# A message-passing kernel: coefficient products in pairs, eight gather buffers, node rows loaded from ScalarE's queue, and half of the residual added by TensorE

### Which function is being tuned?

```python
i, j = (edge_index[0], edge_index[1])
summand = _tensor_product(x[i], edge_attr, [w0, w1, w2, w3, w4])
out = jax.ops.segment_sum(summand, j, num_segments=x.shape[0])
return out / float(np.sqrt(NUM_NEIGHBORS))
...
x = _layernorm(x + _L0_gnn_ref(x, edge_index, edge_attr_9, ...), axis=-1)
```

### Which lines change?

- The five coefficient tiles lie in four PSUM banks as two pairs. Tile 2 is made and multiplied alone, tiles 0 and 1 and tiles 3 and 4 as pairs, with one VectorE instruction of 128x1024 for a pair. The semaphores count three steps a block where they counted five.
- To free a bank, `m_ps` and `xt_ps` are one bank. TensorE waits until ScalarE has copied one content before it writes the other.
- On TensorE a slot begins with the weight matmuls, followed by tiles 3 and 4, the transposes back, the node work, and the next block's transposes and tiles 2, 0 and 1. On ScalarE the copy of `m_ps` comes after the first three tiles of the normalisation.
- TensorE adds the nodes' rows to tiles 0 to 3 of each node block with a matmul by the identity that the sums then accumulate on, and ScalarE copies these four tiles to `ha_y`; VectorE's add covers tiles 4 to 7.
- ScalarE's queue issues the load of the nodes' rows, after that copy. SyncE reads the window positions for two blocks at a time.
- The gather has eight buffers (four before). The normalised rows lie over the tables of the prologue's search.

```diff
--- before.py
+++ after.py
@@ -29,7 +29,8 @@
 WINS = 4
-PE_TILES = 0
+XB = 8
+PE_TILES = 4
 STORED = 1
@@ -114,9 +115,9 @@
         prev = sb("prev", [P, 1])
-        edges = sb("edges", [P, NB, NO])
-        upto = sb("upto", [P, NB, NO])
-        sel = sb("sel", [P, NB, NO])
+        search = sb("search_on", [P, max(3 * NB * NO, WINS * OT * P)])
+        edges, upto, sel = (search[:, i * NB * NO:(i + 1) * NB * NO].rearrange("p (b o) -> p b o", b=NB)
+                            for i in range(3))
         cut = sb("cut", [P, NB])
@@ -133,7 +134,7 @@
         idx = sb("idx", [P, WINS, QT], I32)
-        xg = sb("xg", [P, WINS, QT, P])
+        xg = sb("xg", [P, XB, QT, P])
         ht = sb("ht", [P, WINS * QE], BF16)
@@ -145,7 +146,7 @@
         y = ha_y[:, 0:WINS * OT * P].rearrange("p (w j f) -> p w j f", w=WINS, j=OT)
-        on = sb("on", [P, WINS, OT, P])
+        on = search[:, 0:WINS * OT * P].rearrange("p (w j d) -> p w j d", w=WINS, j=OT)
         st = sb("st", [P, 2, OT, 6])
@@ -155,10 +156,10 @@
         nmr = sb("nmr", [P, 2, OT])
+        c_ps = [ps(f"c_ps{i}", [P, 2, QE]) for i in range(2)]
+        mt_ps = ps("mt_ps", [P, QE])
         xt_ps = ps("xt_ps", [P, QE])
-        c_ps = [ps(f"c_ps{i}", [P, QE]) for i in range(3)]
-        mt_ps = ps("mt_ps", [P, QE])
-        m_ps = ps("m_ps", [P, QE])
+        m_ps = xt_ps
         agg_ps = ps("agg_ps", [P, OT, P])
@@ -195,7 +196,7 @@
         s_lod = sem("s_lod")
-        s_xg = [sem(f"s_xg{i}") for i in range(WINS)]
+        s_xg = [sem(f"s_xg{i}") for i in range(XB)]
         s_ht = [sem(f"s_ht{i}") for i in range(2)]
@@ -288,7 +289,7 @@
             k, r, first = t // AR, t % AR, t % WINS
-            need(sp, s_coef, 5 * (t - 3) + 5 if t >= WINS else 0)
+            need(sp, s_coef, 3 * (t - 3) + 3 if t >= WINS else 0)
             piece = next(i for i, cols in enumerate(PIECES) if (k + 1) * QE <= cols.stop)
@@ -488,10 +489,10 @@
         def pool_gather(pool, q):
-            b = q % WINS
+            b = q % XB
             if q == 0:
                 pool.wait_ge(s_src, 16)
-            need(pool, s_xt, q + 1 - WINS)
+            need(pool, s_xt, q + 1 - XB)
             if q == E_FULL:
@@ -512,14 +513,15 @@
                                         ALU.subtract).then_inc(s_dl, 1)
-            if q + 3 < NQ:
-                pool_gather(pool, q + 3)
+            if q + XB - 1 < NQ:
+                pool_gather(pool, q + XB - 1)
         def pe_transpose(pe, q0, s):
-            b = s % WINS
-            pe.wait_ge(s_xg[b], turns(q0, s, 16 * QT, WINS))
+            b = (q0 + s) % XB
+            pe.wait_ge(s_xg[b], 16 * QT * ((q0 + s) // XB + 1))
             need(pe, s_xtc, q0 + s)
+            need(pe, s_mc, q0 + s - 2)
             for t in range(QT):
@@ -527,15 +529,18 @@
         def pe_coef(pe, q0, s, blocks):
-            for c in blocks:
-                if c == 2 and (s % WINS) % 2 == 0:
-
-                    m = (q0 + s) // 2
-                    pe.wait_ge(s_ht[m % 2], 16 * (m // 2 + 1) + (16 * (2 * PARTS - 1) if m % 2 == 0 else 0))
-
-                need(pe, s_prod, 5 * (q0 + s) + (-1, 0, -4, 2, 3)[c])
-                nc.tensor.matmul(c_ps[c % 3][:, :], gsel_sb[:, c * P:(c + 1) * P],
-                                 ht[:, s % WINS * QE:(s % WINS + 1) * QE], start=True, stop=True).then_inc(s_coef, 1)
+            q, h = q0 + s, side(s)
+            if blocks[0] == 2 and (s % WINS) % 2 == 0:
+
+                m = q // 2
+                pe.wait_ge(s_ht[m % 2], 16 * (m // 2 + 1) + (16 * (2 * PARTS - 1) if m % 2 == 0 else 0))
+
+            need(pe, s_prod, 3 * q + {2: -1, 0: 0, 3: 1}[blocks[0]])
+            pair = c_ps[1 - h if blocks[0] == 0 else h]
+            for i, c in enumerate(blocks):
+                last = nc.tensor.matmul(pair[:, i, :], gsel_sb[:, c * P:(c + 1) * P],
+                                        ht[:, s % WINS * QE:(s % WINS + 1) * QE], start=True, stop=True)
+            last.then_inc(s_coef, 1)
         def pe_aggregate(pe, o):
@@ -563,27 +568,20 @@
             for j in range(0, PE_TILES, OT // 2):
-                nc.tensor.matmul(agg_ps[:, j:j + OT // 2, :], ident, xn[:, xo + j:xo + j + OT // 2, :], start=True,
-                                 stop=True, skip_group_check=True)
+                end = min(j + OT // 2, PE_TILES)
+                nc.tensor.matmul(agg_ps[:, j:end, :], ident, xn[:, xo + j:xo + end, :], start=True, stop=True,
+                                 skip_group_check=True)
         def pe_slot(pe, q0, s, at, nodes):
             q = q0 + s
             h = side(s)
             node = nodes and exists(at, s - LAG, NO)
             if at + s == 0:
-                pe_coef(pe, 0, 0, (2, 0, 1))
-            if exists(at, s - 2, NQ):
-
-                pe.wait_ge(s_mtc, q - 1)
-                need(pe, s_mc, q - 2)
-                for t in range(QT):
-                    last = nc.tensor.transpose(m_ps[:, t * P:(t + 1) * P], mts[:, t * P:(t + 1) * P], perm)
-                last.then_inc(s_m, 1)
-            if node and PE_TILES:
-                pe_add_x(pe, q - LAG)
+                pe_coef(pe, 0, 0, (2,))
+                pe_coef(pe, 0, 0, (0, 1))
             if exists(at, s - 1, NQ):
-                pe.wait_ge(s_prod, 5 * q)
+                pe.wait_ge(s_prod, 3 * q)
                 need(pe, s_mtc, q - 1)
@@ -593,13 +591,24 @@
                 last.then_inc(s_mt, 1)
-            if node:
-                pe_aggregate(pe, q - LAG)
             if exists(at, s, NQ):
                 pe_coef(pe, q0, s, (3, 4))
+            if exists(at, s - 2, NQ):
+
+                pe.wait_ge(s_mtc, q - 1)
+                need(pe, s_mc, q - 2)
+                pe.wait_ge(s_xtc, min(q + 1, NQ))
+                for t in range(QT):
+                    last = nc.tensor.transpose(m_ps[:, t * P:(t + 1) * P], mts[:, t * P:(t + 1) * P], perm)
+                last.then_inc(s_m, 1)
+            if node:
+                if PE_TILES:
+                    pe_add_x(pe, q - LAG)
+                pe_aggregate(pe, q - LAG)
             if exists(at, s + 1, NQ):
                 pe_transpose(pe, q0, s + 1)
-                pe_coef(pe, q0, s + 1, (2, 0, 1))
+                pe_coef(pe, q0, s + 1, (2,))
+                pe_coef(pe, q0, s + 1, (0, 1))
         def ln_stats(yt, sl, tiles):
@@ -668,13 +677,15 @@
             more, stats = nodes and exists(at, s - LAG + 1, NO), nodes and exists(at, s - LAG - 1, NO)
-            def product(c):
+            def product(c, n):
                 if c == 2:
                     dve.wait_ge(s_xtc, q + 1)
                     need(dve, s_mt, q - 1)
-                dve.wait_ge(s_coef, 5 * q + (2, 3, 1, 4, 5)[c])
-                v.tensor_tensor(prod[:, h, c, :], xts[:, h, :], c_ps[c % 3][:, :], ALU.mult).then_inc(s_prod, 1)
+                dve.wait_ge(s_coef, 3 * q + {2: 1, 0: 2, 3: 3}[c])
+                pair = c_ps[1 - h if c == 0 else h]
+                v.tensor_tensor(prod[:, h, c:c + n, :], xts[:, h, :].unsqueeze(1).to_broadcast([P, n, QE]),
+                                pair[:, 0:n, :], ALU.mult).then_inc(s_prod, 1)
             if stats:
@@ -685,16 +696,14 @@
                                     agg_ps[:, PE_TILES:OT, :], ALU.add).then_inc(s_yv, 1)
-            if edge:
-                product(2)
             if norm:
                 ln_scale(dve, o % 2, o - 2)
             if edge:
-                product(0)
+                product(2, 1)
             if norm:
                 ln_shift(dve, o % 2, o - 2)
             if edge:
-                product(1)
+                product(0, 2)
             if stats:
@@ -702,12 +711,10 @@
                 ln_stats(y[:, y1, :, :], p % 2, range(OT)).then_inc(s_st, 1)
-            if edge:
-                product(3)
             if stats:
                 ln_parts(dve, p % 2, p)
             if edge:
-                product(4)
+                product(3, 2)
             if stats:
@@ -727,7 +734,7 @@
         def act_transposed(act, q0, s):
-            need(act, s_prod, 5 * (q0 + s - 1))
+            need(act, s_prod, 3 * (q0 + s - 1))
             act.wait_ge(s_xt, q0 + s + 1)
@@ -742,6 +749,30 @@
                 ln_std(act, n2)
+            if nodes and exists(at, s - LAG - 1, NO) and PE_TILES:
+
+                p, y1 = o - 1, (o - 1) % WINS
+                need(act, s_norm, p - 3)
+                for j in range(0, PE_TILES, OT // 2):
+                    end = min(j + OT // 2, PE_TILES)
+                    act.wait_ge(s_agg, 2 * p + 1 + j // (OT // 2))
+                    last = nc.scalar.copy(y[:, y1, j:end, :], agg_ps[:, j:end, :])
+                last.then_inc(s_y, 1)
+            if nodes and exists(at, s - LAG + 2, NO):
+
+                xo = (o + 2) % WINS
+                if PE_TILES:
+                    need(act, s_agg, 2 * o - 2)
+                if PE_TILES < OT:
+                    need(act, s_yv, o - 1)
+                act.dma_start(xn[:, xo * OT:(xo + 1) * OT, :].rearrange("p j d -> p (j d)"),
```

(45 more changed lines are left out.)

### What does the profiler show before the change?

The page is one execution under the profiler, slowest core; times in us unless marked ns, Lnnn a source line. Parts: engine busy times, 40 slices in busy tenths (PEclk is TensorE's granted clock), DMA queues, the critical chain, the costliest instruction groups (busy, mean ns, idle before and its releaser), DMA issues.

```text
span 774.1 us, 20254 instructions
## 1 busy us (share of the span) xinstructions
PE 549.5 (71%) x5725; PEld 276.0 (36%) x5820; DVE 694.2 (90%) x2121; ACT 517.4 (67%) x1313; POOL 430.9 (56%) x502
## 2 busy tenths in 40 slices
PE   2788587777787767877777776877777787777431
PEld 1234243333443433433333343444333343433220
DVE  4599789989999999999899898999988999999863
ACT  1464477767777776777677675777767767766755
POOL 7675465656666656666646655666556656652000
PEclk9999899999999999999999998999999999999755
DMA  6258899999999999999999999999999999999884
GB/s 184 66 146 228 239 287 289 306 300 315 291 316 309 318 299 297 298 305 287 304 297 321 292 300 287 292 317 309 286 297 299 313 298 303 321 298 292 271 248 173
DMA packets 175151, 216.78 MB, mean 280 GB/s; under 512 B 25039, under 2 KB 129396, under 8 KB 175031
## 3 DMA queue, kind: packets, MB, share of 16 engines
q1 hardware_dynamic: 133814, 112.04, 52.1%
q10 hardware_dynamic: 28673, 77.64, 26.0%
q0 software_dynamic: 12544, 25.72, 13.7%
HBM read 134.82 MB, written 80.41 MB: 278 GB/s over the span
## 4 chain that ended last, share of the span: by engine, by line
DVE 26%; SPq 26%; DMA 22%; issue 13%; PE 6%; ACT 3%; another core or an unknown queue 2%; ACTq 0%; POOL 0%; DVEq 0%; POOLq 0%
SPq L803 21%; DVE prod L677 10%; DMA xn<-nodes_in 9%; DMA msg_scratch<-mrow 7%; DVE st L606 6%; DVE ha_y L686 5%; DMA ht<-harm_scratch 5%; SPq L793 3%; SPq L814 2%; PE c_ps L537 2%; ACT on L646 2%; PE agg_ps L382 2%; PE mt_ps L590 1%; PE mt_ps L593 1%
## 5 line engine op out<-in xcount | busy, mean ns | idle before, releaser
L499 POOL DMA_INDIRECT xg<-x,src_tab x392 | 407.5, 1039 | 146.0 <-issue 138.7
L646 ACT ACTIVATE on<-ha_y,nmr,rstd 128x128 f32<-128x128 f32 x784 | 322.1, 484 | 148.9 <-DVE nmr L636 116.8
L677 DVE TENSOR_TENSOR prod<-xts,c_ps 128x512 f32<-128x512 f32 x490 | 324.1, 667 | 23.8 <-remote 21.1
L537 PE MATMUL c_ps<-ht,gsel_sb 128*128 128x512 bf16 x395 | 143.6, 401 | 163.5 <-DMA ht<-harm_scratch 87.7
L606 DVE BATCH_NORM_STATS2 st<-ha_y 128x6 f32<-128x128 f32 x784 | 160.2, 274 | 0.0
L686 DVE TENSOR_TENSOR ha_y<-xn,agg_ps 128x1024 f32<-128x1024 f32 x98 | 118.7, 1211 | 18.1 <-DMA xn<-nodes_in 18.0
L552 PE MATMUL agg_ps<-win,mask 64*64 64x128 f32 x3136 | 112.8, 282 | 28.3 <-DVE ha_y L686 28.3
L552 PEld LDWEIGHTS agg_ps<-win,mask 64*64 64x64 f32 x3136 | 88.5, 137 | 113.0 <-issue 113.0
L537 PEld LDWEIGHTS c_ps<-ht,gsel_sb 128*128 128x128 bf16 x490 | 42.7, 98 | 234.1 <-DVE prod L677 112.5
L590 PE MATMUL mt_ps<-prod,w_sb 128*32 128x512 f32 x784 | 117.4, 674 | 1.0 <-DVE prod L677 1.0
L513 POOL TENSOR_TENSOR dloc<-win,node_base 128x8 f32<-128x8 f32 x98 | 20.0, 204 | 176.0 <-DMA win<-msg_scratch 161.4
(11 more groups left out here) (67 smaller groups left out, 220.3 us busy)
## 6 DMA issues: line engine op xcount, KB each, us to landing
win<-msg_scratch SPq DMA_DIRECT2D x784, 64.5 KB
xn<-nodes_in SPq DMA_DIRECT2D x98, 512.0 KB
out<-on ACTq DMA_DIRECT2D x98, 512.0 KB
msg_scratch<-mrow ACTq DMA_DIRECT2D x98, 258.0 KB
xg<-x,src_tab POOLq DMA_INDIRECT x392
ht<-harm_scratch SPq DMA_DIRECT2D x48, 60.0 KB
harm_scratch<-hp SPq DMA_DIRECT2D x6, 250.0 KB
harm_scratch<-hp SPq DMA_DIRECT2D x6, 200.0 KB
```

Of the source, the lines that this page charges most:

```text
L499: pool.indirect_dma_start(out=xg[:, b, t, :], out_offset=None, in_=x[:, :], in_offset=bass.IndirectOffsetOnAxis(ap=src_tab[:, c:c + 1], ax ...
L537: nc.tensor.matmul(c_ps[c % 3][:, :], gsel_sb[:, c * P:(c + 1) * P], ht[:, s % WINS * QE:(s % WINS + 1) * QE], start=True, stop=True).then ...
L646: last = nc.scalar.activation(ot[:, j, :], yt[:, j, :], ACT.Identity, bias=nmr[:, sl, j:j + 1], scale=rstd[:, sl, j:j + 1])
L677: v.tensor_tensor(prod[:, h, c, :], xts[:, h, :], c_ps[c % 3][:, :], ALU.mult).then_inc(s_prod, 1)
```

### How long did it take before?

| what | value |
|---|---|
| time, median of 3 runs | 775.57 us (773.11 to 776.35) |
| the profiled execution: its own time | 775.89 us |
| the profiled execution: span in the trace | 774.1 us |
| VectorE (DVE) busy | 694.2 us, 90% of the span |
| TensorE (PE) busy | 549.5 us, 71% |
| ScalarE (ACT) busy | 517.4 us, 67% |
| GpSimd (POOL) busy | 430.9 us, 56% |
| moved by DMA | 216.78 MB, mean 280 GB/s |

### What happened to the run time?

Faster: a run takes 5.7% less time than it did.

The changed kernel takes 731.31 us (median of 4 runs, 729.25 to 732.82), against 775.96 us (773.11 to 777.33) for the kernel before: a ratio of 0.943, with a 95% interval of 0.939 to 0.946. It is 44.6 us faster, where 11 were forecast. Of the experiment with half of VectorE's add left out three of the four runs were slow ones (782.83 to 783.55 us, over 1.5% above its fastest), and the time given is that of the fourth.

The account below looks back on a forecast made before the run. The prediction took the DMA share of 0.99 to bound the middle, leaving 6 us there; 3 us in the tail and 2 to 3 us in the prologue made about 11 us, so 764 us, range 744 to 779.

Parts of the forecast that it names:

- the DMA share as a ceiling: Middle: with the bytes unchanged at a share of 0.99 and 302 GB/s, only about 1% of 600 us, 6 us, can return.
- its own 70 us for VectorE: Middle: 0.7 to 0.8 us saved a slot, some 70 us over 98 slots, if VectorE alone set the pace.
- SyncE's relief: Tail: SyncE loses the node rows' load and half its position reads, for a gain of 3 us.
- The slot was read as 6.7 us: Middle: a slot was taken to last about 6.7 us, with VectorE and the DMA engines both nearly full.
- VectorE's saving: Each slot: half the add saves about 0.53 us, and pairs cost 2.4 us against 2.7; together 0.7 to 0.8 us.
- The products in pairs: VectorE, each slot: two pairs, priced as the add of the same width, cost 2.4 us against 2.7.
- The gathers that run ahead: Prologue: gathers running further ahead gain 2 to 3 us.
- The price: Engines with slack: ScalarE gains a copy of 0.57 us and an issue, TensorE a 512-column matmul of about 0.7 us.
- the chain of the two that was feared for the other side: Shared bank and ScalarE's waits tie TensorE and ScalarE together: 0.1 to 0.2 us more a slot, 788 us; slower had 0.16.

### Why was the prediction wrong?

**The main cause.** The kernel before was held by SyncE's program. In 540 us of its middle SyncE, the engine that issues most of the loads, waited for 4.4 us; the rest went on its own program of issues, position reads and register steps, at 7.06 us a slot (one slot is the work on one edge block and one node block), while VectorE was busy for 515 us. Taking the load of the nodes' rows out of that program, and nothing else, brought 775.5 us to 737.2 us, 38 of the 44.6 us that the whole change gave (ratio 0.952, interval 0.948 to 0.957). The slot fell to 6.68 us, and VectorE was then busy for 539.4 of 540 us.

**It is the issuing, not the bytes.** With the 512 KB of a block's node rows loaded from ScalarE's queue and a load of 1 KB issued by SyncE in their place, the kernel took 766.2 us: 29 of the 38 us were gone again. TensorE's waits for the harmonics' load, 69.9 us in the kernel before and none with the node rows moved, came back as 75.6 us, so they were the sign of a late SyncE. Moving the harmonics' load to ScalarE's queue instead of the node rows gave 741.9 us. Less the waits, SyncE's time a slot fell from 7.00 us to 6.43 us by the first edit and to 6.71 us by the second. After both VectorE was full (539.4 and 540.0 of 540 us); after the second SyncE still was too. The Trainium skill, DMA: Bandwidth & Descriptors, section "Issuing engines are not separate DMA queues", says that starting transfers from several engines saves only the sequencer's time to start them, which is usually small beside the transfer. The runs agree that the issuing engine's time was what the move saved. It was not small in this kernel: SyncE's issues took 4.55 us a slot, and its whole program 7.00 of 7.06 us.

**The failed step: the DMA share as a ceiling.** The prediction took a share of 0.99 at 302 GB/s to mean that the middle, 600 us, could give back only 6 us, and so threw away its own 70 us for VectorE. The same bytes then moved at 325 GB/s with a share of 1.01, and at 319 GB/s with the node rows' queue changed alone. The 97 steps between node blocks gave 53.7 us. The trace of the kernel before already had stretches of 5 us at 263 GB/s with a share of 0.96 and at 340 GB/s with 1.01. In this kernel a share near 1 left room for a higher rate.

**SyncE's relief was seen, but priced in the wrong place.** The prediction gave 3 us to SyncE's relief, in the tail alone. It was worth 38 us, by far the most of it in the middle, where the slot fell from 7.06 to 6.68 us. The row was at hand: 5.09 us from the first to the last of the eight window issues in a slot, and 21% of the chain of work that ended last on that one line:

```profile
SPq L803 21%; DVE prod L677 10%; DMA xn<-nodes_in 9%; DMA msg_scratch<-mrow 7%; DVE st L606 6%; DVE ha_y L686 5%; DMA ht<-harm_scratch 5%; SPq L793 3%; SPq L814 2%; PE c_ps L537 2%; ACT on L646 2%; PE agg_ps L382 2%; PE mt_ps L590 1%; PE mt_ps L593 1%
```

**The slot was read as 6.7 us.** One slot of VectorE's timeline lasted 6.73 us; the mean over 97 slots was 7.06 us. The 0.33 us between them is the time for which VectorE stood idle (24.9 us of 540, or 0.33 us a slot), and it would have shown that VectorE wasn't what held every slot.

**VectorE's saving was right in size for the add, and came in second.** Taking half the add of the nodes' rows off VectorE was priced at 0.53 us a slot; the two adds measure 1.21 and 0.68 us. With that half left out of the kernel before and nothing else changed, the kernel took 771.1 us in one run, level with the fastest of the kernel before (771.3 to 777.7 us), where 0.53 us a slot would have given 52 us. With SyncE relieved it gained: the changed kernel with VectorE adding all eight tiles took 749.3 us, with TensorE adding four 731.3 us, so 18 us. The products in pairs were priced at 0.3 us a slot less, by 0.68 us for a single one and 1.21 us for a pair. By the starts a single product holds VectorE for 0.60 us and a pair for 1.13 us, so two pairs save 0.14 us (2.40 against 2.26). No run shows a shorter slot through them: 6.71 us with pairs, 6.68 us without, VectorE adding all tiles and the node rows on ScalarE's queue in both. The two kernels also differ in the shared bank, the order of work and the gather buffers, so this isn't a test of the pairs alone.

**The gathers that run ahead had the wrong sign at the start.** The prediction gave the eight gather buffers 2 to 3 us of gain in the prologue. The first mask, with which the work on node blocks begins, came at 78.8 us, not at 68.8, since GpSimd issues thirteen blocks of gathers ahead of what that mask needs. In the changed kernel with four buffers it came at 68.6 us, behind nine blocks. What eight give back is in the middle, 6.51 against 6.57 us a slot. The net, 726.6 us with four and 731.3 with eight, isn't clear of the noise.

**The price was right on ScalarE and too low on TensorE.** The copy took 567 ns (0.57 us forecast). The matmul by the identity was priced at 0.7 us, by the mean of one record of the weight matmuls. One such matmul has two records in the trace, and it kept TensorE busy for 1.09 us a slot (107.2 us over 98 slots). Both went into slack: TensorE was busy for 488.9 and ScalarE for 460.0 of 540 us, and the chain of the two that was feared for the other side didn't form. The changed kernel was slower than the kernel before only with the node rows' load back on SyncE's queue, and by another path: 797.8 us, with SyncE full again (7.8 us of waits in 540) and TensorE waiting for the node rows for 57.8 us. In its profiled execution 9.1 of the 15.0 us that it spans more come ahead of the first mask, as with any of the kernels with eight gather buffers, 7.9 us are slots of 7.14 us, and the end is 2.0 us shorter. So without SyncE's relief the work taken off VectorE bought nothing.

**What stays open.** In the kernel before a window issue took 333 ns in the median and up to 2.18 us. What stretches the long ones wasn't tried. 9 of the 38 us, between the load of 512 KB and the one of 1 KB in its place, aren't attributed: they may lie there or between the two chips that the two runs were made on. In the changed kernel SyncE's own time is 6.38 of 6.51 us a slot, the nearest to full; that it sets the pace there too isn't shown by a run. TensorE's granted clock in the middle was 0.96 of full speed before, 1.00 with the node rows moved and 0.97 with the 1 KB load in their place. It went with TensorE's waits, and no run separates what it gave; TensorE was busy for 409 of 540 us before, so its work didn't fill the slot. The shared bank, the new order of work and the position reads for two blocks weren't undone one by one.

### What carries over to other kernels?

Ask of every engine, the one that only issues transfers too, how long it waited in the stretch in question; the one that waited least is the first suspect, even where the profile lists no busy time for it, and taking one instruction off it tells. Don't take a DMA share near 1 for a bandwidth limit by itself; look for a stretch or a sibling kernel with a higher rate at the same share. Take the pace of a loop from the first and last start of an instruction that comes once a turn, not from one turn, and when prefetch is deepened, look at what stands behind it in the issuing engine's program. Before pricing an instruction by its record, count how many records one of them has and when the next instruction begins.

### What did the hardware show that was not expected?

- The core's DMA engines moved the same mix of packets at 302, 319 and 325 GB/s with shares of 0.99, 1.02 and 1.01.
- One more transfer of 8 bytes for each of 128 partitions in SyncE's program made a slot 0.30 us longer and the kernel 29 us slower.
- Reading the window positions for two blocks at a time saved SyncE nothing: in the middle of the changed kernel a read of 16 took 1.60 us on average, every second slot (0.77 us a slot), and in the kernel before a read of 8 took 0.71 us in every slot.
